# A macaron block on one core: the second grouped FFN fed from token rows placed into one DRAM region per group

### Which function is being tuned?

```python
x = x + 0.5 * ffn(layernorm(x))          # first FFN
x = x + attention(layernorm(x))          # 16 heads of 8, masked softmax, per sequence of 256
x = x + 0.5 * ffn(layernorm(x))          # second FFN, same weights

def ffn(x):                              # x: 8192 tokens of 128
    macro = sigmoid(x @ macro_w)         # 4 groups, the best one is kept, weight v/(v + eps)
    micro = sigmoid(x . micro_w)         # 2 experts in each group, both kept, normalized to their sum
    w = macro_full[:, :, None] * micro_full
    h = silu(x @ gate_w) * (x @ up_w)    # 8 experts of width 256; only a token's own group has w != 0
    return sum_e w[e] * (h[e] @ down_w[e])
```

### What does the change do?

The second router's work is cut into six parts of the batch (7, 7, 7, 5, 3 and 3 sequences). Four parts are routed by DVE between the reductions of the attention, one small operation behind each; the fifth in the last sequence, the sixth after it. The ranks of a part come from two small PE products behind the router product of a sequence; running ends of the four regions (`region_end`) take the place of a sum over all tiles. Each of the 64 tiles of rows is scattered by POOL into `regions` in DRAM, some of them behind the masks of the attention. Each row carries its own token number (`ID`, so a row grows from 132 to 133 numbers). The second FFN loads a pair of slots as one block of 256 consecutive rows whose start is read from a table, and scatters its results by the number in the row. The second inverse sort, the second copy of `rows` to DRAM and the second FFN's gathers are gone. The 48 tiles of first-FFN results that were loaded in one transfer early in the attention come in six transfers, one behind each of the first sequences. In both sorts the matrix for the ranks has -1 where it had 0 and 0 where it had 1, which saves one operation of the first sort.

```diff
-X1_CHUNKS = (0, 2, 8, 16, NT)
-ROW = C + 4
+X1_CHUNKS = (0, 2, 8, 16, 24, 32, 40, 48, 56, NT)
+ROW = C + 5
+REGION = TOK + PAIR
+SINK = GROUPS * REGION
+PART_ENDS = (0, 7, 14, 21, 26, 29, 32)
...
+        def moved_behind(b, g):
+            for c in range(LAST_PART - 1):
+                first_b, (t, n) = PART_ENDS[c + 1] + 5, part_tiles(c)
+                places = [(bb, gg) for bb in range(first_b, first_b + 6) for gg in range(4)
+                          if bb < BATCH and (bb % 2 == 1 or gg % 2 == 1)][0:n]
+                if (b, g) in places:
+                    return c, t + places.index((b, g))
+            return None
...
+            def write_pads():
+                sp.wait_ge(ends_known, 1)
+                for k in range(GROUPS):
+                    at = sp.value_load(pad_at[0:1, k:k + 1], ...)
+                    sp.dma_start(regions[bass.ds(at, PAIR), :]..., pad_rows[:, :, :]).then_inc(pads_out, 16)
+
+            def load_slots():
+                sp.wait_ge(rt_pos, 2)
+                sp.wait_ge(pv_done, 4 * BATCH)
+                sp.wait_ge(pads_out, 16 * (GROUPS + 1))
+                sp.wait_ge(moved, 16 * NT)
+                for j in range(SLOT_PAIRS):
+                    u = (2 * j) % RING
+                    for k in range(2):
+                        sp.wait_ge(f_scat[u + k], 16 * loads(1, 2 * j + k))
+                    at = sp.value_load(slot_source[0:1, 2 * j:2 * j + 1], min_val=0, max_val=SINK)
+                    sp.dma_start(slot_rows[:, u:u + 2, :],
+                                 regions[bass.ds(at, PAIR), :].rearrange("(k p) c -> p k c", k=2)).then_inc(
+                                     pair_load[u // 2], 16)
...
-                for c in range(3):
+                for c in range(X1_HEAD):
                     load_x1(c)
...
-                load_x1(3)
                 send_negmax(0, 0, 0)
+                load_x1(X1_HEAD)
...
+                    if known(b) and X1_HEAD + 1 + b < 9:
+                        load_x1(X1_HEAD + 1 + b)
...
-            store_rows(1)
+            write_pads()
+            load_slots()
             all_scattered(1)
...
+            def move_rows(c, t):
+                pool.wait_ge(part_ready, c + 1)
+                g.indirect_dma_start(regions[:, :], bass.IndirectOffsetOnAxis(ap=pos[:, t:t + 1], axis=0),
+                                     rows[:, t, :], None, bounds_check=SINK - 1,
+                                     oob_is_err=False).then_inc(moved, 16)
...
                     if has["main"]:
                         mask_probs(b, 0)
+                        move_behind(b, 0)
...
             attention()
+            move_rest()
             ffn(1)
...
+            def route_behind(b, unit):       # called behind each unit of maxima()
+                for c in range(LAST_PART - 1):
+                    begun = PART_ENDS[c + 1] + 2
+                    if b == begun:
+                        route(c, unit)
+                    if b == begun + 1:
+                        if unit < 7:
+                            route(c, 12 + unit)
+                        if unit == 7:
+                            route(c, 27)
+                    if b == begun + 2:
+                        if unit < 5:
+                            route(c, 30 + unit)
+                        else:
+                            route(c, 14 + unit)
...
+            def route_last_part():
+                c = LAST_PART
+                for k in range(19):
+                    route(c, k)              # rsqrt, scale, best group, one-hot
+                route(c, 27)
+                dve.wait_ge(rt_rank, 2)
+                route(c, 28, total=TOTAL)
+                route(c, 29, rank=RANK)
+                route(c, 30)
+                route(c, 31)
+                dve.wait_ge(rt_step, route_count[0])
+                step(v_.tensor_copy(pad_at[:, :], region_end[:, :]))
+                dve.sem_inc(ends_known, 1)
+                for k in range(32, 35):
+                    route(c, k)              # place of each token
+                for k in range(19, 27):
+                    route(c, k)              # expert weights, then part_ready
...
             attention()
-            dve.wait_ge(x2_step, X2_STEPS * BATCH)
-            rsqrt(rows[:, :, RSTD], rows[:, :, RSTD], NT)
-            scale_logits(b_free, B_USES)
-            sort(1)
+            route_last_part()
+            slot_sources()                   # 18 small operations: slot_group, slot_source
             ffn(1)
...
             def bank_b(use):
                 wait(pe, b_free, use)
+                if not early_b[0]:
+                    pe.wait_ge(rank_read, ranks[0])
+                    early_b[0] = True
...
+            def last_ranks():
+                ...
+                unread_products(MAXB[0], 15)
+                ...
+                t_.matmul(RANK[:, 0:n], lower[:, :], onehotb[:, 0:n], start=True, stop=True)
+                t_.matmul(TOTAL[:, 0:n], onesb[:, :], onehotb[:, 0:n], start=True, stop=True).then_inc(rt_rank, 1)
+                unread_products(MAXB[0], 36)
```

More of the change, by code:

```diff
@@ L211, in macaron @@
         rt_pos = sem("route_pos")
+        pad_made = sem("pad_rows_made")
+        pads_out = sem("pads_out")
+        part_ready = sem("part_ready")
+        rank_read = sem("rank_read")
+        moved = sem("rows_moved")
+        ends_known = sem("region_ends_known")
+        pair_load = [sem(f"pair_load{u}") for u in range(RING // 2)]
         f_upc = sem("slot_up_copied")
@@ L229, in macaron @@
         f_scat = [sem(f"slot_scattered{u}") for u in range(RING)]
-        x1_in = [sem(f"x1_in{i}") for i in range(4)]
+        x1_in = [sem(f"x1_in{i}") for i in range(9)]
         ln1_done = sem("ln1_done")
@@ L375, in attention_loop, with part_tiles, rank_part @@
                 iteration(BATCH // 4, v)
+        def part_tiles(c):
+            return 2 * PART_ENDS[c], 2 * (PART_ENDS[c + 1] - PART_ENDS[c])
+        def rank_part(b):
+            for c in range(LAST_PART):
+                if b == (PART_ENDS[c + 1] + 3 if c < LAST_PART - 1 else BATCH - 1):
+                    return c
+            return None
[6 more added lines that the diff above has]
+                    return c, t + places.index((b, g))
+            return None
         def loads(r, s):
@@ L563, in more_constants, with region_constants @@
                 g.memset(slot_f[:, :], 0.0).then_inc(const_done, 1)
+            def region_constants():
+                for k in range(GROUPS):
+                    step(g.memset(region_start[:, k:k + 1], float(k * REGION)))
+                    step(g.memset(region_end[:, k:k + 1], float(k * REGION)))
+                step(g.iota(rows[:, :, ID:ID + 1].rearrange("p t c -> p (t c)").bitcast(I32), pattern=[[P, NT]],
+                            base=0, channel_multiplier=1))
+                step(g.memset(pad_rows[:, :, :], 0.0))
+                step(g.iota(pad_rows[:, :, ID:ID + 1].rearrange("p t c -> p (t c)").bitcast(I32), pattern=[[0, 2]],
+                            base=NO_TOKEN, channel_multiplier=0))
+                pool.sem_inc(pad_made, 1)
             def query_mask():
@@ L613, in fetch @@
                                              bounds_check=TOK - 1, oob_is_err=False).then_inc(f_load[u], 16)
[L615 to L621, removed]
+                if r == 0:
+                    pool.wait_ge(weights_lo, 1)
+                    step(g.memset(slot_rows[:, :, :], 0.0))
+                    pool.wait_ge(inv_ids, 1)
+                    pool.wait_ge(rows_out, 16 * 8)
+                    for s in range(AHEAD):
+                        fetch(s)
@@ new lines, in move_behind, with move_rest @@
+            def move_behind(b, g4):
+                at = moved_behind(b, g4)
+                if at is not None:
+                    move_rows(at[0], at[1])
+            def move_rest():
+                begun = [at for at in (moved_behind(b, g4) for b in range(BATCH) for g4 in range(4)) if at is not None]
+                for c in range(LAST_PART + 1):
+                    t, n = part_tiles(c)
+                    for k in range(t, t + n):
+                        if (c, k) not in begun:
+                            move_rows(c, k)
@@ L754, in sort, with exp_part @@
                         numbers(i, w)
+            def exp_part(c):
+                n = part_tiles(c)[1]
+                act.wait_ge(rt_exp_in, c + 2)
+                s_.activation(sig[:, :, 0:n], sig[:, :, 0:n], ACT.Exp, scale=-1.0).then_inc(rt_exp, 1)
             def ffn(r):
@@ L866, in norm_ahead @@
             def norm_ahead(n, k):
-                act.wait_ge(ln1_scales, 1 if 4 * n + k < SCALED else 2)
+                act.wait_ge(ln1_scales, 1 + sum(4 * n + k >= end for end in SCALED[1:3]) if known(n) else 3)
                 act.wait_ge(a_full, use_xnT(n - 1) + 1)
@@ L955, in iteration @@
                         exps(b, 2, (1, 2))
+                    if rank_part(b) is not None and b < BATCH - 1:
```

(174 more changed lines are left out.)

58 lines of the change are left out of this document (48 added, 10 removed).

### What did one profiled run look like?

One profiled execution on the slowest core, in us unless ns is written; L12 is line 12 of the kernel. 1 busy time (PEld: TensorE's weight loads), 2 busy tenths in 40 slices (PEclk: granted clock), 3 DMA queues, 4 the chain that ended last, 5 costly groups with the idle time before them and its releaser, 6 DMA issues.

```text
span 1058.3 us, 25999 instructions
## 1 busy us (share of the span) xinstructions
PE 890.3 (84%) x8305; PEld 706.4 (67%) x8305; DVE 776.0 (73%) x3693; ACT 660.8 (62%) x1434; POOL 588.6 (56%) x723
## 2 busy tenths in 40 slices
PE   7736999999866888898888888888887289999995
PEld 6725999989624565566556556655654169999995
DVE  5495777777575888888888788888884857666663
ACT  5535777767214676776776677677666167777662
POOL 4105777777243465665555566555533047777773
PEclk9999999999986899999999999999999589999998
DMA  9071331111257433444333344444310431111110
GB/s 290 2 163 32 89 87 51 49 48 46 58 168 192 103 90 96 110 115 114 106 101 95 97 106 121 109 107 106 105 37 2 105 85 47 48 49 48 49 46 21
DMA packets 79981, 92.41 MB, mean 87 GB/s; under 512 B 9604, under 2 KB 70732, under 8 KB 74856
## 3 DMA queue, kind: packets, MB, share of 16 engines
q1 hardware_dynamic: 70888, 73.62, 26.3%
q0 software_dynamic: 8960, 17.14, 5.8%
HBM read 59.15 MB, written 30.48 MB: 85 GB/s over the span
## 4 chain that ended last, share of the span: by engine, by line
PE 35%; DVE 23%; issue 12%; DMA 10%; ACT 9%; POOL 8%; SPq 1%; POOLq 0%; ACTq 0%; DVEq 0%
DVE bank L1245 10%; PE bank L1491 5%; POOL prob L611 5%; ACT prob L913 4%; DMA q_stack<-negmaxT 4%; PE bank L1528 3%; DMA prob<-token_rows,ids 3%; PE bank L1459 3%; PE bank L1590 3%; PE bank L1460 3%; PE bank L1461 3%; DVE maxs L1245 3%; PE bank L1404 2%; PE bank L1574 2%; PE bank L1533 2%
## 5 line engine op out<-in xcount | busy, mean ns | idle before, releaser
L1245 DVE CUSTOM_DVE_ANT_0 bank<-bank,mask_qk 128x256 f32<-128x256 f32 (+1 forms) x1024 | 331.2, 390 | 82.3 <-PE bank L1553 78.2
L662 POOL TENSOR_SCALAR_AFFINE_SELECT prob<-prob 128x512 f32<-128x512 f32 x256 | 159.1, 637 | 197.3 <-ACT prob L913 197.0
L913 ACT ACTIVATE prob<-bank 128x512 f32<-128x512 f32 x384 | 219.5, 606 | 47.2 <-PE bank L1569 32.1
L611 POOL DMA_INDIRECT prob<-token_rows,ids x140 | 144.5, 1032 | 113.0 <-DVE ids L1149 70.7
L1194 DVE TENSOR_TENSOR ffn_space<-ffn_space,bank 128x512 f32<-128x512 f32 x140 | 96.1, 686 | 84.3 <-ACT ffn_space L788 66.4
L1491 PE MATMUL bank<-down_s,ffn_space 128*128 x1120 | 151.1, 278 | 5.2 <-DVE ffn_space L1194 4.4
L1491 PEld LDWEIGHTS bank<-down_s,ffn_space 128*128 128x128 f32 x1120 | 136.9, 192 | 11.0 <-issue 10.5
L1245 DVE DVE_READ_ACCUMULATOR2_ANT maxs<- 128x1 f32 x1024 | 144.0, 141 | 0.0
L1569 PE MATMUL bank<-q_stack,k_stack 98*128 98x256 bf16 x512 | 99.0, 275 | 19.0 <-DMA q_stack<-negmaxT 18.6
L766 ACT ACTIVATE pv_s<-prob 128x128 f32<-128x128 f32 x140 | 67.7, 492 | 74.9 <-DMA prob<-token_rows,ids 74.8
L1553 PE MATMUL bank<-k_stack,q_stack 96*128 96x256 bf16 x512 | 95.5, 279 | 3.8 <-DVE maxs L1245 2.8
(11 more groups left out here) (194 smaller groups left out, 2010.3 us busy)
## 6 DMA issues: line engine op xcount, KB each, us to landing
q_stack<-qk_parts SPq DMA_DIRECT2D x32, 576.0 KB
k_stack<-qk_parts SPq DMA_DIRECT2D x96, 192.0 KB
qk_parts<-ffn_space SPq DMA_DIRECT2D x64, 192.0 KB, 2.3
token_rows<-rows SPq DMA_DIRECT2D x16, 528.0 KB, 7.9
rows<-in_x SPq DMA_DIRECT2D x8, 512.0 KB, 7.1
rows<-x SPq DMA_DIRECT2D x1, 3120.0 KB, 15.1
prob<-token_rows,ids POOLq DMA_INDIRECT x140, 2.6
x<-norm_space,ids POOLq DMA_INDIRECT x70, 2.3
```

The lines of the kernel that those rows point to most:

```text
L611: g.indirect_dma_start(slot_rows[:, u, :], None, row_dram[r][:, :], bass.IndirectOffsetOnAxis(ap=ids[:, s:s + 1], axis=0), bounds_check=TO ...
L662: g.affine_select(out=some, in_=some, compare_op=ALU.is_ge, fill=0.0, base=0, pattern=[[0, 4], [1, P]], channel_multiplier=-1).then_inc(pr ...
L913: s_.activation(dst, src[:, :], ACT.Exp).then_inc(st_free, 1)
L1245: ins = v_.tensor_tensor_reduce(src[:, j * keys:(j + 1) * keys], src[:, j * keys:(j + 1) * keys], mask_qk[:, 0:keys], 1.0, LEAST, ALU.add, ...
```

### How long did it take before?

| | before |
|---|---|
| median of 3 runs | 1063.76 us |
| profiled execution, its own time | 1060.07 us |
| its span in the trace | 1058.3 us |
| PE busy | 890.3 us (84%) |
| DVE busy | 776.0 us (73%) |
| ACT busy | 660.8 us (62%) |
| POOL busy | 588.6 us (56%) |
| chain that ended last | PE 35%, DVE 23%, issue 12%, DMA 10%, ACT 9%, POOL 8% |
| PE busy in 450 to 500 us (attention) | 44.39 of 50 us |
| DVE busy in 450 to 500 us | 42.45 of 50 us |
| PE busy in 820 to 840 us (second sort) | 3.32 of 20 us |
| PE busy in 900 to 1000 us (second FFN) | 96.21 of 100 us |

### What did the forecast say?

The prediction took one serial chain, nearly all DVE's sort and its inverse, then first gathers, to bound the kernel between the stages. From 1063.8 us: -18 between stages, +9 routing, +3 waits and moves, -3 early load gives 1055 us, range 1044 to 1065.

### Did it help?

| | before | changed |
|---|---|---|
| median | 1062.88 us (4 runs) | 1078.39 us (4 runs, 1068.93 to 1082.52) |
| span of the profiled execution | 1058.3 us | 1074.2 us |
| its own time | 1060.07 us | 1075.96 us |

A forecast was written before the change was run, and what follows sets the result against it.

The forecast's parts named there:

- Routing in the attention: Attention: about 35 small DVE operations per part for four parts, some 19 us of DVE, half, 9 us, in the time.
- The early load of 48 tiles in six transfers instead of one: Early attention: the 48-tile transfer no longer delays the first maxima (DMA 5.46 us against 2.84 us later); 3 us credited.
- Moves of rows behind the masks and the wait for the ranks: Attention: PE's wait until ranks are read and POOL's moves between masks add 3 us; most moves fit POOL's waits.
- Between the stages: Last logits scaled to second FFN's first product: 39.1 us, a serial chain, becomes about 21 us, so 18 us saved.
- The forecast gap of 21 us: Between the stages: 27 DVE steps, rank wait, six scatters, landing, first block load, norm and transposes, about 21 us.
- The second FFN: Second FFN: stays as it is, since PE was busy 96.21 of 100 us; fewer gathers on POOL give nothing.
- The strongest way to the other side: Attention: every DVE operation and PE stall on the chain, slower maxima DMA: 19 + 5 + 15 against 21 saved, 1082 us; slower 0.14.
- The slower transfers: Attention, in the slower case: scatters of 128 small rows slow the maxima's DMA by 1 us in some 15 sequences.

### Why was the prediction wrong?

The forecast was 1055 us and faster; measured was 1078.39 us, slower by 1.3% (interval 1.0 to 1.6%). The main cause is the routing of four of the six parts of the batch inside VectorE's stream of maxima. With its 152 operations left out and all else kept the kernel took 1052.78 us, a ratio of 0.9905 instead of 1.0132 to the kernel before.

**Routing in the attention, forecast 9 us, measured about 22 us: the step that failed.** The prediction put 19 us of VectorE there (0.12 to 0.15 us an operation) and let half of it reach the time. When the operations were left out, VectorE's busy time fell by 29.7 us, and the stretch from the first FFN's first product to the last router product by 21.7 us. So the work was half as large again, and nearly three quarters of it reached the time instead of half. Two things in the trace bear on the sizes.

First, a small operation's time is not its own where GpSimd works. Timeline of the changed kernel, VectorE and GpSimd near 515 us:

```profile
515.28 1.15 POOL L745 TENSOR_TENSOR ffn_space<-ffn_space 128x512 f32<-128x512 f32 x1
...
515.36 1.10 DVE L1452 TENSOR_TENSOR region_end<-region_end,pos_i 128x4 f32<-128x4 f32 x1
```

An addition of 4 numbers in a partition took 1.10 us and ended as GpSimd's operation did, while an addition of 14 numbers at 524.57 us took 0.17 us. In the Trainium skill, "SBUF — State Buffer", section "SBUF: two separate sides", the pair of ports that the two engines share goes for a whole instruction to one of them, and a VectorE operation with two inputs in SBUF waits for a GpSimd operation that reads SBUF. The trace agrees: 1.10 us against 0.17 us. It is not one case alone: of the 136 routing operations between 480 and 837 us that the timeline lists singly, the 70 that began while GpSimd had an operation running took 0.45 us on average, the other 66 took 0.21 us. Even these are above the 0.12 to 0.15 us of the forecast. The maxima, which read their scores from PSUM, took 0.387 us on average against 0.390 us before, so they do not show it.

Second, TensorE slowed. Windows of ten microseconds, changed kernel (PE, PEld, DVE, ACT and POOL busy, granted clock, DMA share, GB/s):

```profile
449.00:459.00 10.00, 7.46 (x58) 4.69 (x55) 9.91 (x55) 6.05 (x13) 5.25 (x7) 0.67 0.26 79
519.00:529.00 10.00, 8.06 (x78) 4.61 (x75) 9.90 (x68) 6.82 (x18) 5.07 (x8) 0.83 0.13 39
743.00:753.00 10.00, 8.37 (x70) 5.06 (x67) 9.93 (x70) 5.81 (x13) 4.52 (x7) 0.66 0.14 42
```

VectorE is full there, and TensorE's granted clock falls from 2.4 GHz towards 1.2 GHz (0.66 to 0.83 on average). From 400 to 800 us of the kernel before no window of five microseconds is below 1.00. The first of the three windows lies ahead of any routing: it follows a computation of reciprocal deviations, and the kernel without the routing has it too (0.83 from 450 to 460 us). The other two, and one more at 810 to 825 us (0.50 in the middle), lie where parts are routed; without the routing no window from 460 us to the last maxima is below 1.00. TensorE was busy 1.00 of 2 us just ahead of the falls at 524 and 746 us. Not every stall did it: after 718 to 720 us, with 0.26 of 2 us busy, the clock stayed at 1.00. By these windows TensorE ran some 20 us at 1.2 GHz while parts were routed, which can have cost at most half of that, an estimated 10 of the 22 us. How much it did cost was not separated.

**The copy ahead of the first FFN was not in the forecast at all; the first FFN starts 8.4 us later.** The row grew from 528 to 532 bytes by its token number, and the copy to DRAM landed after 13.9 us in place of 8.1 us. The prediction put nothing for it. In the old kernel the longer row alone cost a ratio of 1.0137; in the changed one a 528-byte copy brought the first FFN back from 100.38 to 91.64 us and the median to 1070.22 us.

**The early load of 48 tiles in six transfers instead of one, forecast 3 us won, was a loss.** The prediction had the one load delay the transfer of the first maxima, and at first that was right: the maxima came 10.7 us late in the first sequence, against the kernel before, and 1.4 us in the second. It came back at once: the transfer of the second sequence's maxima stands in the chain with 8.18 us instead of 1.86 us. Then the two computations of reciprocal deviations (16 and 32 tiles) stand in VectorE's stream of maxima, where the second takes 5.5 us (444.65 to 450.13 us) and the lateness grows by 3.9 and 3.4 us. The one computation of 48 tiles before took 3.2 us, from 355.00 us on, where VectorE was not in the chain. With the single load put back the median was 6.4 us lower, 1071.98 us, though its trace shows only 2.1 us less in the stretch up to the last router product.

**Moves of rows behind the masks and the wait for the ranks, forecast 3 us: about 8 us for the moves alone.** With all moves put off until after the attention the stretch up to the last router product was 10.7 us shorter, 2.2 us of them before any move. This is from one trace, and kernels with the same attention differ by some 5 us in it. That trace also has the interplay of moves and routing worst in the last sequences. The wait for the ranks was not isolated. That stretch grew by 32.9 us in all; the costs within it overlap and need not add up to this.

**Between the stages, forecast 18 us saved: 13.6 us were.** The mechanism was right: the 39.4 us from the last router product to the second FFN became 25.9 us. What was missed are 15 products that nobody reads ahead of the last rank products, 6.09 us at the lower clock; with these put behind the ranks the gap was 21.9 us. The forecast gap of 21 us nearly held but for them. Moves also follow each other every 1.28 us and not 1.03 us, as the engine issues for 0.30 us between two.

**The second FFN, forecast unchanged, got 11.9 us shorter.** A PE busy 96.21 of 100 us was taken as full. From 1000 to 1050 us it had been busy only 45.0 of 50 us, and ACT had waited 29.8 us for gathers. With blocks loaded by another queue TensorE was busy all of the 150 us. No run takes this part back alone, but it is no accident of one trace: from its first product to the end this FFN took 181.3 to 182.4 us in six traces with blocks, and 193.6 and 193.8 us in two with gathers.

The strongest way to the other side that the prediction named came closest: every VectorE operation and TensorE stall on the chain, and 15 us from slower transfers of the maxima, 1082 us. That its total is so near is in part luck. The slower transfers are not in the trace: the score products waited 14.6 us for these transfers, against 18.6 us before. The dearer routing and the late first FFN took their place.

### What carries over to other kernels?

Work moved out of a gap into a pipelined stage is priced by the engine stream it enters, at the durations that small operations have beside the other engines there, and the clock of the engine behind it has to be watched too. VectorE was busy 85% of the time in the attention (42.45 of 50 us), and of 30 us of fragments it took in only a quarter without loss; the 13.6 us of the emptied gap did not pay for the rest. A row's length is part of a change: four bytes more per row moved an unrelated stage by 8 us. Where a stage looks full at 96%, the waits of its feeders still tell whether the last per cent are to be had.

### What did the runs show of the hardware?

Storing 64 rows per partition to DRAM in eight transfers: 528-byte rows landed after medians of 7.7 to 8.5 us, 532-byte rows after 12.9 to 14.1 us, in both kernels, with the same number of rows. A VectorE addition of 4 numbers per partition took 1.10 us while GpSimd ran a 1.15 us operation; small VectorE operations took 0.45 us on average beside a running GpSimd operation and 0.21 us otherwise. Indirect scatters of 128 rows of 532 bytes cost GpSimd 0.98 us each and followed each other every 1.28 us.
